# Pairwise attention: the shared lower logit as a 129th entry of each row

## The diff under test

The tiles `e_min`, `e_lr` and `p2` get rows of 132 elements, of which 129 are used. The bounded logit of the lower rows is written to entry 128, and the leaky ReLU, the maximum and exp run over 129 entries. The reduction writes the negated maximum itself. exp of entry 128 is `w_low`, and it is now in the sum that exp accumulates; the sum of the column adds `w_low` times the count of lower rows less one. Eight small tiles and eight semaphores go, one small tile comes, set once.

```diff
             def pair_exps(g):
                 act.wait_ge(neg_max_ok, g + 1)
-                nc.scalar.activation(w_low[:], t_diff[:], ACT.Exp).then_inc(w_low_ok, 1)
                 for t in range(TG):
-                    last = nc.scalar.activation(p2[:, t, :], e_lr[:, t, :], ACT.Exp, bias=neg_max[:, t:t + 1],
+                    last = nc.scalar.activation(p2[:, t, 0:P + 1], e_lr[:, t, 0:P + 1], ACT.Exp, bias=neg_max[:, t:t + 1],
                                                 accum_out=up_sum[:, t:t + 1])
                 last.then_inc(p2_ok, 1)
...
-                nc.vector.tensor_reduce(low_count[:], low_mask[:], axis=AX.X, op=ALU.add)
+                nc.vector.tensor_reduce(low_count[:], low_mask[:], axis=AX.X, op=ALU.add).then_inc(setup["low_count"], 1)
+                dve.wait_ge(setup["low_count"], 1)
+                nc.vector.tensor_scalar(more_low[:], low_count[:], -1.0, None, ALU.add)
...
                 dve.wait_ge(pair_done, g + 1)
-                nc.vector.tensor_tensor(t_min[:].rearrange("p (j b) -> p j b", j=T),
+                nc.vector.tensor_tensor(e_min[:, :, P].rearrange("p (j b) -> p j b", j=T),
                                         bank[0][1][:, CH - GB:CH].unsqueeze(1).broadcast_to([P, T, GB]),
                                         low_bound[:].unsqueeze(2).broadcast_to([P, T, GB]),
                                         ALU.min).then_inc(t_min_ok, 1)
                 dve.wait_ge(e_min_ok, g + 1)
-                nc.vector.scalar_tensor_tensor(e_lr[:], e_min[:], SLOPE, e_min[:], ALU.mult,
-                                               ALU.max).then_inc(e_lr_ok, 1)
+                dve.wait_ge(t_min_ok, g + 1)
+                nc.vector.scalar_tensor_tensor(e_lr[:, :, 0:P + 1], e_min[:, :, 0:P + 1], SLOPE, e_min[:, :, 0:P + 1],
+                                               ALU.mult, ALU.max).then_inc(e_lr_ok, 1)
                 dve.wait_ge(e_lr_ok, g + 1)
-                nc.vector.tensor_reduce(e_max[:], e_lr[:], axis=AX.X, op=ALU.max).then_inc(e_max_ok, 1)
-                dve.wait_ge(t_min_ok, g + 1)
-                nc.vector.scalar_tensor_tensor(t_lr[:], t_min[:], SLOPE, t_min[:], ALU.mult,
-                                               ALU.max).then_inc(t_lr_ok, 1)
-                dve.wait_ge(e_max_ok, g + 1)
-                dve.wait_ge(t_lr_ok, g + 1)
-                nc.vector.tensor_tensor(j_max[:], e_max[:], t_lr[:], ALU.max).then_inc(j_max_ok, 1)
-                dve.wait_ge(j_max_ok, g + 1)
-                nc.vector.tensor_tensor(t_diff[:], t_lr[:], j_max[:], ALU.subtract)
-                nc.vector.tensor_scalar(neg_max[:], j_max[:], -1.0, None, ALU.mult).then_inc(neg_max_ok, 1)
+                nc.vector.tensor_reduce(neg_max[:], e_lr[:, :, 0:P + 1], axis=AX.X, op=ALU.max,
+                                        negate=True).then_inc(neg_max_ok, 1)

             def pair_sums(g):
-                dve.wait_ge(w_low_ok, g + 1)
-                nc.vector.tensor_tensor(low_sum[:].rearrange("p (j b) -> p j b", j=T),
-                                        w_low[:].rearrange("p (j b) -> p j b", j=T),
-                                        low_count[:].unsqueeze(2).broadcast_to([P, T, GB]),
-                                        ALU.mult).then_inc(low_sum_ok, 1)
-                dve.wait_ge(low_sum_ok, g + 1)
                 dve.wait_ge(p2_ok, g + 1)
-                nc.vector.tensor_tensor(all_sum[:], low_sum[:], up_sum[:], ALU.add).then_inc(all_sum_ok, 1)
+                for j in range(T):
+                    last = nc.vector.scalar_tensor_tensor(all_sum[:, j * GB:(j + 1) * GB], w_low[:, j * GB:(j + 1) * GB, 0],
+                                                          more_low[:, j:j + 1], up_sum[:, j * GB:(j + 1) * GB],
+                                                          ALU.mult, ALU.add)
+                last.then_inc(all_sum_ok, 1)
```

More of the change, by code:

```diff
@@ L101, in four_layer_gnn @@
         low_count, low_bound = sb("low_count", [P, T]), sb("low_bound", [P, T])
[L102 to L107, removed]
+        ROW = 4 * (P // 4 + 1)
+        e_min = sb("e_min", [P, TG, ROW])
+        e_lr = sb("e_lr", [P, TG, ROW])
+        p2 = sb("p2", [P, TG, ROW])
+        neg_max = sb("neg_max", [P, TG])
+        w_low = p2[:, :, P:P + 1]
+        more_low = sb("more_low", [P, T])
         up_sum, all_sum, col_inv = sb("up_sum", [P, TG]), sb("all_sum", [P, TG]), sb("col_inv", [P, TG])
@@ L181, in four_layer_gnn @@
         pair_done, hh_done, s_done = sem("pair_done"), sem("hh_done"), sem("s_done")
[L182 to L185, removed]
+        t_min_ok, e_min_ok, e_lr_ok, neg_max_ok = sem("t_min_ok"), sem("e_min_ok"), sem("e_lr_ok"), sem("neg_max_ok")
+        p2_ok, all_sum_ok, col_inv_ok = (sem(f"{n}_ok") for n in ("p2", "all_sum", "col_inv"))
         hh_up_ok, hh_low_ok, out2_done = sem("hh_up_ok"), sem("hh_low_ok"), sem("out2_done")
@@ L193, in four_layer_gnn @@
             "oth_t", "othersT", "u_t", "u_cols", "u_sum", "up1", "low_raw", "any",
-            "some", "edgeless", "low_mask",
+            "some", "edgeless", "low_mask", "low_count",
             "mask3", "cum", "row_tot", "base_t", "row_base", "row_end", "rank", "ended", "sel",
@@ L343, in pair_low @@
                 pool.wait_ge(hh_up_ok, g + 1)
-                nc.gpsimd.tensor_tensor(hh_low[:], hh_up[:], w_low[:].unsqueeze(2).broadcast_to([P, TG, D]),
+                nc.gpsimd.tensor_tensor(hh_low[:], hh_up[:], w_low.broadcast_to([P, TG, D]),
                                         ALU.mult).then_inc(hh_low_full, 1)
@@ L749, in pair_scores @@
                 dve.wait_ge(s_done, g + 1)
-                nc.vector.tensor_tensor(e_min[:].rearrange("p (j b) i -> p j b i", j=T),
+                nc.vector.tensor_tensor(e_min[:, :, 0:P].rearrange("p (j b) i -> p j b i", j=T),
                                         bank[2][1][:].rearrange("p (j b i) -> p j b i", j=T, b=GB),
@@ L795, in pair_low_full @@
                 dve.wait_ge(hh_up_ok, g + 1)
-                nc.vector.tensor_tensor(hh_low[:], hh_up[:], w_low[:].unsqueeze(2).broadcast_to([P, TG, D]),
+                nc.vector.tensor_tensor(hh_low[:], hh_up[:], w_low.broadcast_to([P, TG, D]),
                                         ALU.mult).then_inc(hh_low_full, 1)
@@ L1127, in pair_upper @@
                     for jt in range(T):
-                        mm(tiles(bank[2][1][:])[:, b, :], p2[:, jt * GB + b, :], hh_up[:, jt * GB + b, :],
+                        mm(tiles(bank[2][1][:])[:, b, :], p2[:, jt * GB + b, 0:P], hh_up[:, jt * GB + b, :],
                            start=False, stop=jt == T - 1, shared=True)
```

## The program it belongs to

```python
h = x @ others_weight
u1 = h @ a1
u2 = h @ a2
idx1, idx2 = _pair_indices(n)          # k1, k2 = 2m, 2m+1 with m = i*n + j; //n below n*n, else %n
e = u1[:, idx1] + u2[:, idx2]
e = jnp.where(e >= 0, e, ALPHA * e)    # ALPHA = 0.1
att = jnp.where(adj > 0, e, NEG_BIG)
att = jax.nn.softmax(att, axis=1)
out = jnp.einsum('bik,bkl->bil', att, h)
out = out + x @ self_weight
```

## Baseline

| | before |
|---|---|
| median of 3 runs | 420.47 us |
| span of the profiled execution | 416.9 us |
| TensorE busy | 390.3 us (94%) |
| VectorE busy | 338.6 us (81%) |
| ScalarE busy | 211.3 us (51%) |
| GpSimd busy | 202.1 us (48%) |
| chain that ended last, by engine | PE 68%, DVE 16%, issue 6%, ACT 5% |

### One profiled run, no edit

How to read it: one execution, slowest core, us unless ns; L and a number is a source line. 1 busy time by engine, 2 the same in 40 slices (tenths; PEclk the granted TensorE clock), 3 DMA queues, 4 the chain that set the end, 5 groups by cost and what they waited for, 6 DMA issues and landing times.

```text
span 416.9 us, 9004 instructions
## 1 busy us (share of the span) xinstructions
PE 390.3 (94%) x2906; PEld 356.2 (85%) x2906; DVE 338.6 (81%) x1193; ACT 211.3 (51%) x497; POOL 202.1 (48%) x274
## 2 busy tenths in 40 slices
PE   7788999999999999999999999999999999999877
PEld 6668888898979899898989897989989898887756
DVE  2985778979797988979797979888797978778883
ACT  3726254655656555546455565555464655423221
POOL 4623242565463647383655636373737464433132
PEclk9879999999999999999999999999999999999998
DMA  6232200000000000000000000000000000000001
GB/s 170 76 95 84 88 16 1 2 0 26 0 25 0 25 0 0 25 0 25 0 25 0 25 0 25 0 15 10 0 25 0 25 2 25 2 25 2 1 27 51
DMA packets 19551, 9.83 MB, mean 24 GB/s; under 512 B 1744, under 2 KB 19408, under 8 KB 19536
## 3 DMA queue, kind: packets, MB, share of 16 engines
q1 hardware_dynamic: 18832, 9.18, 7.6%
q10 hardware_dynamic: 704, 0.46, 0.5%
HBM read 5.44 MB, written 4.19 MB: 23 GB/s over the span
## 4 chain that ended last, share of the span: by engine, by line
PE 68%; DVE 16%; issue 6%; ACT 5%; SPq 1%; DMA 1%; DVEq 1%; POOL 1%
PE wide L970 33%; PE bank2b L970 10%; PE bank0b L970 10%; DVE xn L609 9%; PE bank0a L970 5%; PE bank2a L970 4%; PE wide L978 2%; ACT z_hi L398 2%; PE bank0b L978 2%; PE bank0a L978 2%; DMA x_all<-in_x_dram 1%; DVE stats L593 1%; POOL rstd L269 1%; DVE x_all L744 1%; ACT p L465 1%
## 5 line engine op out<-in xcount | busy, mean ns | idle before, releaser
L265 POOL TENSOR_TENSOR var_eps<-meanvar,eps_t 128x4 f32<-128x4 f32 x64 | 14.0, 219 | 136.3 <-DVE meanvar L600 136.3
L609 DVE TENSOR_SCALAR xn<-x_all,meanvar,rstd 128x128 f32 (+1 forms) x192 | 69.9, 428 | 1.4 <-POOL rstd L269 1.3
L269 POOL TENSOR_TENSOR rstd<-var_eps,minus_half 128x4 f32<-128x4 f32 x64 | 65.4, 1022 | 3.8
L307 POOL TENSOR_TENSOR pT<-exp_s,adjT 128x512 f32<-128x512 f32 x32 | 40.8, 1276 | 49.8 <-ACT exp_s L443 49.8
L593 DVE BATCH_NORM_STATS2 stats<-x_all 128x6 f32 (+1 forms) x256 | 55.3, 278 | 6.0 <-DMA x_all<-in_x_dram 4.2
L970 PE MATMUL wide<-z_hi,adjT_hi 128*128 128x256 f32 x192 | 58.1, 302 | 0.7 <-DVE z_lo L809 0.6
L970 PE MATMUL wide<-z_hi,adjT_lo 128*128 128x256 f32 x192 | 54.3, 283 | 0.0
L970 PE MATMUL wide<-z_lo,adjT_hi 128*128 128x256 f32 x192 | 54.2, 282 | 0.0
L398 ACT ACTIVATE z_hi<-wide 128x512 fp32r<-128x512 f32 (+1 forms) x51 | 29.2, 572 | 31.6 <-PE wide L970 31.6
L970 PE MATMUL wide<-w_hop_hi,hT_hi 128*128 128x256 f32 x128 | 42.6, 333 | 2.6 <-DVE hT_lo L823 1.6
L809 DVE TENSOR_TENSOR z_lo<-wide,z_hi 128x512 fp32r<-128x512 f32 (+1 forms) x51 | 32.9, 647 | 10.1 <-ACT z_hi L398 10.1
(11 more groups left out here) (195 smaller groups left out, 1112.8 us busy)
## 6 DMA issues: line engine op xcount, KB each, us to landing
x_all<-in_x_dram SPq DMA_DIRECT2D x32, 128.0 KB, 2.2
out_dram<-x_all SPq DMA_DIRECT2D x32, 128.0 KB, 1.8
w_raw<-in_L_gnn_weight_dram SPq DMA_DIRECT2D x1, 448.0 KB, 5.8
adj_nat<-in_adj_dram ACTq DMA_DIRECT2D x1, 256.0 KB, 6.3
w<-in_L_gnn_W_dram SPq DMA_DIRECT2D x2, 64.0 KB, 4.6
q_nat<-in_L_gnn_q_dram ACTq DMA_DIRECT2D x1, 64.0 KB, 2.3
k_nat<-in_L_gnn_k_dram ACTq DMA_DIRECT2D x1, 64.0 KB, 2.5
v_sb<-in_L_gnn_v_dram ACTq DMA_DIRECT2D x1, 64.0 KB, 6.3
```

What stands on the lines that cost most here:

```text
L265: nc.gpsimd.tensor_tensor(var_eps[n][:], meanvar[n][:, :, 1], eps_t[:], ALU.add).then_inc(var_eps_ok[n], 1)
L269: nc.gpsimd.tensor_tensor(rstd[n][:], var_eps[n][:], minus_half[:], ALU.pow).then_inc(rstd_ok[n], 1)
L307: nc.gpsimd.tensor_tensor(pT[:, b], exp_s[:, b], adjT[:], ALU.mult).then_inc(pT_ok[b], 1)
L609: last = nc.vector.tensor_scalar(xn[n][:, t, :], x_all[:, g, t, :], meanvar[n][:, t, 0:1], rstd[n][:, t:t + 1], ALU.subtract, ALU.mult)
```

## On the chip

The edit cost 4.9% of the run time.

The changed kernel takes 439.36 us (median of 4 runs, 438.98 to 441.34) where the kernel before took 420.51 us in the same comparison. The ratio is 1.0492, 95% interval 1.0455 to 1.0529: slower by 18.9 us. The span of the profiled execution went from 416.9 to 437.4 us.

The account below looks back on a forecast made before the run. The prediction took TensorE to bound the loop, so the loop gives nothing, the setup 0.1 us or nothing, and the tail saves 0.5 us: 420.47 - 0.5 = 420.0 us, with 418.9 to 420.9 in 8 cases of 10.

Parts of the forecast that it names:

- TensorE bounds the loop and VectorE is not behind: Loop: TensorE waits only for layer 3's normalised tiles, 6.3 us in 11 steps; z_lo stands 0.18 us idle for ScalarE.
- the change saves 0.6 us a step until `hh_up`: Loop, between z_lo and VectorE's next idle time: fewer small operations, estimated 0.6 us a step by the time hh_up is written.
- VectorE's next waits grow by what is saved: Loop: VectorE's waits for h_diag (1.0 us) and TensorE (0.68 us) grow, the rest of the step stays, gain nothing.
- The rival: Loop: earlier hh_up makes GpSimd's passes meet VectorE's work or slower 132-element rows, 0.12 us a step, 421.9 us; slower: 0.08.
- the tail saves 0.5 us, once: Tail, last group's softmax: 0.85 us from maximum to exp, less handover, leaky ReLU, exp and sum costs, saves 0.5 us once.

Follow-up runs that it names:

- after with six operations back: The changed kernel plus six independent small VectorE operations, results unused, after the negated maximum: 420.12 us, ratio to the kernel before 1.001.

## Afterwards

### Why the prediction was wrong

The main cause: the change brings GpSimd's passes of layer 2 forward by 0.41 us against the rest of the step. The second of them, and the GpSimd operation right behind it, then meet VectorE's normalisation of layer 1, and each holds up one of its instructions. The four normalising instructions take 3.12 us instead of 1.11, TensorE waits 1.55 us for them in each step, and eleven steps carry nearly all of the loss. It is shown from both sides: the changed kernel with GpSimd's second pass held until that normalisation is done took 415.65 us instead of 439.36, with 0.41 us of useless VectorE work in each step it took 420.12, and the kernel before with only the four small VectorE operations between maximum and exp taken out (the lower rows' part in the maximum is then missing) took 440.79, in one run.

- The forecast that TensorE bounds the loop and VectorE is not behind held for the kernel it was read from. Before `z_lo`, the low part of layer 1's product, VectorE stands 0.18 us idle for ScalarE before the change and 0.19 us after it.
- The forecast that the change saves 0.6 us a step until `hh_up` was right in kind and too large. The work on the logits went from 2.70 to 2.33 us (start of `e_min` to start of layer 3's `hT_lo`), because the leaky ReLU now starts 0.28 us after the shared logit's minimum where it was 0.08; the sums took 0.58 us where they took 0.60. Together 0.39 us.
- The forecast that VectorE's next waits grow by what is saved, that the rest of the step stays where it is, and that the loop therefore gives nothing: this is the step that failed. VectorE's wait for `h_diag`, a result of ScalarE, did grow, from 1.00 to 1.41 us, and VectorE itself arrived no earlier behind it. But ahead of that wait VectorE had released GpSimd. GpSimd's part of the step begins when layer 1's mean and variance are written, then come the reciprocal deviation and the two passes of layer 2, and all of that moved forward by 0.41 us while the normalisation, held by `h_diag`, stayed. Their distance shrank from 0.94 to 0.53 us. One normalising instruction alone takes 0.34 us (the median) and four take 1.11, so they start (1.11 - 0.34) / 3 = 0.26 us apart: the last would start 0.77 us after the first, the third 0.52. A pass at 0.94 us let all four in, one at 0.53 us held the third. That one was close: by the records the third starts 0.02 us ahead of the pass (234.26 + 0.26 = 234.52 against 234.54) and is held all the same, while a start 0.16 us or 0.17 us ahead got in.
- The price of that step, which the forecast put at nothing: 3.12 - 1.11 = 2.01 us of VectorE, less 2.01 - 1.55 = 0.46 us that TensorE had to spare by its starts (13.07 us from layer 3's transposes to layer 1's before, 14.62 after), plus 0.22 us because the four transposes take 0.66 us of the chain after a wait and 0.44 us without one: 1.77 us a step. The first such step lost 0.7 us, the next eleven 1.76 each, 20.1 us by the starts of the normalisation. The first of them starts 0.4 us earlier, the last takes 3.16 us where it took 2.07 (the kernel before had one collision there), and the tail gives 0.37 back: 20.1 - 0.4 + 1.1 - 0.4 = 20.4 us, where the spans differ by 20.5. The timed medians differ by 18.9, since the profiled execution of before was one of its short ones (a run with its span of 416.9 us took 418.61 us, the median is 420.51).
- The rival, that an earlier `hh_up` sets GpSimd's passes on VectorE's work or that rows of 132 elements are slower to walk, 0.12 us a step: its first half was the mechanism, priced at a fifteenth of the 1.77 us measured, and all ways to a slower kernel together had 8 chances in 100 (its 421.9 us is 420.47 + 12 x 0.12 and leaves out the 0.5 us given to the tail). Its second half was next to nothing: the leaky ReLU over the longer rows took 0.70 us where it took 0.68, the maximum 0.69 us as before. The collision was also released by another thing than named: `hh_up` was there long before, and it is the mean and variance that GpSimd waits for (5.28 us idle for them). The trace of before had the price in it. Layer 3's normalisation took 2.10 us for the same four instructions with a GpSimd product of 1.27 us beside it, and layers 1 and 2 took 1.11 us. Three lines of before, VectorE's and GpSimd's order of time between 224 and 228 us, showed 0.94 us of distance and 0.77 us needed, a margin of 0.17 us at most against 0.6 us that were to be moved.
- The forecast that the tail saves 0.5 us, once, was right in kind; 0.37 us was measured (5.09 to 4.72 us from the shared logit's minimum to the end of `hh_up`). The handover into the leaky ReLU cost 0.27 us where 0.08 us were there before, and the sum in two instructions took 0.36 us of the chain where one took 0.17.

The Trainium skill has the rule behind this. Its page "SBUF — State Buffer", section "SBUF: two separate sides", says that VectorE and GpSimd share one pair of ports, that it is an exclusive lock and not a split of bandwidth, and that "the other fully blocks"; it names VectorE's operations in a two-port mode among those that take the lock. The traces agree: the third normalising instruction ends 0.08 us after GpSimd's pass and the fourth 0.08 us after GpSimd's next operation, so they wait for it and are not merely slowed. The page "VectorE: DVE Perf Modes", section "Mode 2×_2P — use both read ports for one tensor", says that fp32 `tensor_scalar` from SBUF runs in such a mode and an operation with a PSUM operand cannot. The trace agrees there too: in the kernel before, the sum into `x_all` that reads PSUM starts at 226.68 us, inside GpSimd's pass of 225.82 to 227.14 us, and takes 0.69 us, as long as at 210.70 us with nothing on GpSimd beside it.

### What to carry to other kernels

Work taken off an engine with slack is not free of effect: whatever it releases before its next wait moves forward, while what it does after that wait stays. So list what the engine signals between the saving and its next idle time, follow each to the engine that starts on it, and look at which neighbours then overlap. Where the trace has the same instruction at two durations (here 1.11 and 2.10 us for four), find what runs beside the slow one, and take the distance to it as a margin that any shift can use up; if the order matters, a wait that fixes it (here 1.46 us of idle GpSimd, worth 23.7 us) is safer than a distance that happens to hold.

### What the runs showed that was not expected

The loss is a staircase and not a slope. Distances of 0.94, 0.67 and 0.53 us between the two starts gave 1.11, 2.08 and 3.12 us for the same four instructions, about 1 us for each instruction that is held; at 0.29 us it was no worse, 3.14 us. There the second and the third were held, for 1.41 and 1.30 us, and the fourth took 0.33: two GpSimd operations in a row held one instruction each. So 0.14 us of VectorE work in a step, two operations on two elements per partition, was worth 13 us of kernel.

TensorE's clock changed the kernel's time with the work unchanged. Windows over the 24 products behind the last transposes and the time ahead of them, in the kernel before (columns: window, its length, busy us and instructions of PE, PEld, DVE, ACT and POOL, granted clock, DMA share, GB/s):

```profile
402.00:407.00 5.00, 2.75 (x14) 1.80 (x13) 4.27 (x10) 1.21 (x4) 4.03 (x5) 1.00 0.00 0
407.15:411.51 4.36, 4.36 (x25) 4.36 (x25) 1.50 (x3) 0.77 (x2) 0.87 (x1) 0.61 0.05 14
```

And in the changed kernel with the wait in GpSimd:

```profile
400.00:405.00 5.00, 2.75 (x13) 1.76 (x12) 4.28 (x10) 1.34 (x4) 3.89 (x5) 1.00 0.00 0
405.28:408.11 2.83, 2.83 (x26) 2.83 (x25) 1.36 (x3) 0.77 (x2) 0.88 (x1) 1.00 0.00 0
```

Both kernels had 2.75 us of matmuls in the 5 us ahead, waiting for VectorE's statistics and normalisation. In the one the clock granted for the block then had a mean of 0.61, so most of it ran at 1.2 GHz, the lower level, and it took 4.36 us. In the other it stayed at 2.4 GHz and took 2.83 us. The repeated runs of the kernel before reach from 417.38 to 420.53 us, the longer ones with a mean clock over the span of 0.988 and the shortest with 0.996. Of the six profiled kernels three took 4.1 to 4.4 us for this block (before, after, and after with six operations back) and three took 2.8 to 2.9, so it does not follow the change. What decides it in this place is open; it was not tried.
